# An LSTM over gathered neighbours: a third tile copied row by row, node order by partition, last unit in halves

## The edit

ScalarE copies two tiles of a pass, those of units 25 and 51, instead of one. Their rows are copied half a pass ahead of use: in units 26 to 49 of the pass before for unit 25, in units 0 to 23 for unit 51. The work comes in threes of units: a read of 16 places, then eight copies, then eight. GpSimd no longer gathers the tile of unit 25 in passes 1 to 7. SyncE reads 32 places at a time. A tile of nodes is now every 48th node instead of 128 in a row, so that a partition's nodes are contiguous in x and in the output. In the last step's last unit the cell, tanh, hidden state, projection and sum are done in two halves, and the projection of the third last unit comes after the products of the last one.

```diff
+SYNC_LOADED = 32
-    ACT_UNIT = sched.body - 1
+    ACT_UNITS = [2 * sched.width - 1, sched.body - 1]
...
-        act_rows = first_feat[:, 1, :]
+        act_rows = [normed[:, :, :].rearrange("p a d -> p (a d)"), first_feat[:, 1, :]]
...
+        def halves(i, k):
+            if sched.last_step(i, k) and k == LAST_UNIT:
+                return [slice(n0, n0 + W // 2) for n0 in HALVES]
+            return [slice(0, width(sched.group(k)))]
...
         def is_copied(i, k):
-            return k in (COPIED_UNIT, ACT_UNIT) and not (isinstance(i, int) and i == 0)
+            return k in (COPIED_UNIT, *ACT_UNITS) and not (isinstance(i, int) and i == 0)
...
-            xv = x[0:full_tiles * P, :].rearrange("(n p) d -> p n d", p=P)
+            xv = x[0:full_tiles * P, :].rearrange("(p n) d -> p n d", p=P)
+            outv = out[0:full_tiles * P, :].rearrange("(p n) d -> p n d", p=P)
+            tablev = table[0:full_tiles * P, :].rearrange("(p n) g -> p n g", p=P)
...
-                for r0 in range(COPIED_ROWS * s, COPIED_ROWS * (s + 1), LOADED):
+                for r0 in range(COPIED_ROWS * s, COPIED_ROWS * (s + 1), SYNC_LOADED):
...
-                for r0 in range(0, tail, LOADED):
+                for r0 in range(0, tail, SYNC_LOADED):
...
             def project(k):
...
+                if k == LAST_UNIT - 2:
+                    pe.wait_ge(cand_active, sched.unit(final, LAST_UNIT) + 1)
...
-            for s in range(STEPS):
-                for n, first in enumerate((0, TAIL_AT)):
-                    r0, k0 = COPIED_ROWS * s + LOADED * n, sched.width * s + first
-                    copy_work[k0] = ("read", r0, r0 + LOADED)
-                    for m in range(LOADED // TPG):
-                        copy_work[k0 + 1 + m] = ("issue", r0 + TPG * m, r0 + TPG * (m + 1))
+            for n, k0 in enumerate((HALF, 0)):
+                for r0 in range(0, P, LOADED):
+                    k = k0 + 3 * (r0 // LOADED)
+                    copy_work[k] = ("read", n, r0, r0 + LOADED)
+                    copy_work[k + 1] = ("issue", n, r0, r0 + LOADED // 2)
+                    copy_work[k + 2] = ("issue", n, r0 + LOADED // 2, r0 + LOADED)
...
-                    act.wait_ge(rows_used, sched.full(i - 1, ACT_UNIT) + 1)
+                    act.wait_ge(rows_used, sched.full(i - n, ACT_UNITS[n]) + 1)
...
             def new_cell(i, k):
...
-                nc.vector.tensor_tensor(cell[:, g, 0:n], ps[:, 4 * buf + FORGET, 0:n], input_part[:, buf, 0:n], ALU.add
-                                        ).then_inc(cell_ready, 1)
+                for n in halves(i, k):
+                    nc.vector.tensor_tensor(cell[:, g, n], ps[:, 4 * buf + FORGET, n], input_part[:, buf, n], ALU.add
+                                            ).then_inc(cell_ready, 1)
```

More of the change, by code:

```diff
@@ L102, in lstm_gnn @@
     assert sched.group(COPIED_UNIT) * TPG + COPIED_TILE == COPIED_COLUMN
-    ACT_UNIT = sched.body - 1
-    assert sched.group(ACT_UNIT) * TPG + COPIED_TILE == ACT_COLUMN
+    ACT_UNITS = [2 * sched.width - 1, sched.body - 1]
+    assert all(sched.group(k) * TPG + COPIED_TILE == ACT_COLUMN for k in ACT_UNITS)
     assert STEPS * BIG % SLOTS == 0 and STEPS % 2 == 0
@@ L111, in lstm_gnn @@
     ROW = gates * 4
-    n_starts = n_steps + 2 * sched.passes
+    n_starts = n_steps + 3 * sched.passes
     tail_starts = nc.dram_tensor("tail_starts", (n_starts, P), I32, kind="Internal").ap()
@@ L184, in lstm_gnn @@
         copied_starts = sb("copied_starts", [1, P], I32)
-        act_starts = sb("act_starts", [1, P], I32)
+        act_starts = sb("act_starts", [1, 2, P], I32)
         cell = sb("cell", [P, GROUPS + 2, W])
@@ L251, in lstm_gnn @@
         copied_landed = sem("copied_landed")
-        act_starts_loaded = sem("act_starts_loaded")
-        act_landed = sem("act_landed")
+        act_starts_loaded = [sem(f"act_starts_loaded{n}") for n in range(2)]
+        act_landed = [sem(f"act_landed{n}") for n in range(2)]
         copies_cleared = sem("copies_cleared")
@@ L294, in first_bank, with projection_bank @@
             return INPUT if r == 1 else 4 * (first_units[r] % 2) + FORGET
+        LAST_UNIT = sched.body - 1
+        HALVES = [0, W // 2]
+        def halves(i, k):
+            if sched.last_step(i, k) and k == LAST_UNIT:
+                return [slice(n0, n0 + W // 2) for n0 in HALVES]
+            return [slice(0, width(sched.group(k)))]
+        def projection_bank(k, part=0):
+            bank = CAND if k == LAST_UNIT - 2 else (FORGET, INPUT)[part] if k == LAST_UNIT else OUTPUT
+            return 4 * (k % 2) + bank
         def is_copied(i, k):
-            return k in (COPIED_UNIT, ACT_UNIT) and not (isinstance(i, int) and i == 0)
+            return k in (COPIED_UNIT, *ACT_UNITS) and not (isinstance(i, int) and i == 0)
         def tail_copies(i, s):
@@ L334, in _, with store_tile @@
             sp.dma_start(w_lin_sb[:, :], w_lin_t).then_inc(weights_loaded, 16)
-            def store_tile(t, k, n):
+            def store_tile(t, k):
                 sp.wait_ge(table_row_ready, t + 1)
-                sp.dma_start(table[bass.ds(t * P, n), :], table_rows[0:n, k, :]).then_inc(table_stored[k], 16)
+                if isinstance(t, int) and t == full_tiles:
+                    sp.dma_start(table[full_tiles * P:n_tiles * P, :], table_rows[:, k, :]).then_inc(table_stored[k], 16)
+                else:
+                    sp.dma_start(tablev[:, bass.ds(t, 1), :], table_rows[:, k:k + 1, :]).then_inc(table_stored[k], 16)
             with sp.Fori(0, full_tiles // 4) as c:
                 for k in range(4):
-                    store_tile(4 * c + k, k, P)
-            store_tile(full_tiles, 0, P)
+                    store_tile(4 * c + k, k)
+            store_tile(full_tiles, 0)
             sp.wait_ge(tail_idx_scaled, 1)
@@ L376, in copy_rows @@
                     sp.sem_inc(tails_cleared, 1)
-                for r0 in range(COPIED_ROWS * s, COPIED_ROWS * (s + 1), LOADED):
+                for r0 in range(COPIED_ROWS * s, COPIED_ROWS * (s + 1), SYNC_LOADED):
                     copy_some(lambda a, b: copied_starts[:, a:b], lambda r: copied_rows[r:r + 1, :],
-                              r0, r0 + LOADED, copied_landed)
+                              r0, r0 + SYNC_LOADED, copied_landed)
             def copy_tail(i, s):
@@ L390, in copy_tail @@
                 sp.sem_inc(tails_cleared, 1)
-                for r0 in range(0, tail, LOADED):
+                for r0 in range(0, tail, SYNC_LOADED):
                     copy_some(lambda a, b: row_starts[:, buf, a:b], lambda r: tail_rows[r:r + 1, buf, :],
-                              r0, min(r0 + LOADED, tail), tail_landed[buf])
+                              r0, min(r0 + SYNC_LOADED, tail), tail_landed[buf])
             def load_steps(i):
@@ L415, in _ @@
                 g = sched.group(k)
-                n0, t0 = g * W, g * TPG
+                t0 = g * TPG
+                if k == sched.width - 1:
+                    for part, first in enumerate(HALVES):
+                        t1, c = t0 + first // P, TPG // len(HALVES)
+                        sp.wait_ge(out_ready, k + 1 + part)
+                        sp.dma_start(outv[:, t1:t1 + c, :], x_sb[:, t1:t1 + c, :]).then_inc(out_stored, 16)
+                    continue
                 sp.wait_ge(out_ready, k + 1)
                 if g < BIG:
-                    sp.dma_start(out[n0:n0 + W, :].rearrange("(n p) d -> p n d", p=P), x_sb[:, t0:t0 + TPG, :]
-                                 ).then_inc(out_stored, 16)
-                else:
-                    sp.dma_start(out[n0:n_nodes, :], x_sb[0:tail, full_tiles, :]).then_inc(out_stored, 16)
-            sp.wait_ge(out_stored, 16 * GROUPS)
+                    sp.dma_start(outv[:, t0:t0 + TPG, :], x_sb[:, t0:t0 + TPG, :]).then_inc(out_stored, 16)
+                else:
+                    sp.dma_start(out[full_tiles * P:n_nodes, :], x_sb[0:tail, full_tiles, :]).then_inc(out_stored, 16)
+            sp.wait_ge(out_stored, 16 * (GROUPS + len(HALVES) - 1))
         @block.gpsimd
@@ L554, in project @@
             def project(k):
-                g, bank = sched.group(k), 4 * (k % 2) + OUTPUT
-                pe.wait_ge(h_computed, sched.unit(sched.passes - 1, k) + 1)
+                g = sched.group(k)
+                final = sched.passes - 1
+                if k == LAST_UNIT - 2:
+                    pe.wait_ge(cand_active, sched.unit(final, LAST_UNIT) + 1)
+                if k < LAST_UNIT:
+                    pe.wait_ge(h_computed, sched.unit(final, k) + 1)
                 for j in range(TPG if g < BIG else 1):
                     m = P if g < BIG else tail
+                    if k == LAST_UNIT and j * P in HALVES:
+                        pe.wait_ge(h_computed, sched.unit(final, k) + 1 + HALVES.index(j * P))
+                    part = sum(j * P >= n0 for n0 in HALVES) - 1 if k == LAST_UNIT else 0
```

(108 more changed lines are left out.)

## The computation

```python
h = jnp.maximum(_layernorm(x, axis=-1), 0.0)
seq = h[dst].reshape(6250, 32, 128)
def step(carry, x_t):
    h, c = carry
    gates = x_t @ w_ih.T + h @ w_hh.T + b          # b = b_ih + b_hh
    i, f, g, o = jnp.split(gates, 4, axis=-1)
    c = sigmoid(f) * c + sigmoid(i) * tanh(g)
    h = sigmoid(o) * tanh(c)
    return ((h, c), None)
(h, _), _ = jax.lax.scan(step, (h0, h0), jnp.swapaxes(seq, 0, 1))
return x + h @ w_lin.T + b_lin
```

## Where the time went without the edit

| what | value |
|---|---|
| time, median of 3 (lowest to highest) | 1944.66 us (1944.25 to 1945.55) |
| profiled execution: its time, its span | 1945.94 us, 1944.1 us |
| busy: PE, DVE, ACT, POOL | 1869.8, 1352.0, 1397.4, 1441.9 us |
| mean granted TensorE clock | 0.994 of full |
| ACT tanh of the cell, L761: count, busy, idle before | 416, 252.1 us, 460.4 us (454.6 of it for DVE's cell) |
| row copies by SyncE: tail rows, copied rows | 3286, 896 |
| row copies by ScalarE | 896 |

### Its profile

How to read it: one execution, slowest core, us unless ns; L and a number is a source line. 1 busy time by engine, 2 the same in 40 slices (tenths; PEclk the granted TensorE clock), 3 DMA queues, 4 the chain that set the end, 5 groups by cost and what they waited for, 6 DMA issues and landing times.

```text
span 1944.1 us, 44270 instructions
## 1 busy us (share of the span) xinstructions
PE 1869.8 (96%) x11166; PEld 1551.8 (80%) x11166; DVE 1352.0 (70%) x2382; ACT 1397.4 (72%) x2565; POOL 1441.9 (74%) x1529
## 2 busy tenths in 40 slices
PE   8999999999999999999999999999899999999998
PEld 3478888888788888888878888788787888888787
DVE  8877777667676676666767676667576676667665
ACT  5876777777677776777767777677676777777765
POOL 6777777777777777777777777777777777777773
PEclk9999999999999999999999999999999999999999
DMA  9777777777777777777777777777777777777775
GB/s 292 234 205 214 208 217 218 218 217 218 219 217 219 218 216 220 218 217 217 218 218 219 217 218 218 219 217 217 218 218 219 217 217 217 218 219 216 218 227 164
DMA packets 155097, 424.18 MB, mean 218 GB/s; under 512 B 35266, under 2 KB 48036, under 8 KB 154812
## 3 DMA queue, kind: packets, MB, share of 16 engines
q0 software_dynamic: 119536, 389.91, 68.1%
q1 hardware_dynamic: 33320, 29.03, 4.9%
q10 hardware_dynamic: 1956, 2.11, 0.4%
HBM read 404.85 MB, written 16.07 MB: 217 GB/s over the span
## 4 chain that ended last, share of the span: by engine, by line
SPq 33%; DVE 20%; issue 19%; ACT 13%; PE 8%; POOL 5%; DMA 3%; ACTq 1%; DVEq 0%; POOLq 0%
SPq L367 24%; SPq L363 7%; DVE cell L1071 6%; ACT cell L732 6%; DVE input_part L1056 5%; ACT ps L726 5%; DVE h_lo L1090 5%; POOL rows L472 5%; PE ps L610 3%; DVE ps L1064 2%; DMA gate_table<-rows 2%; PE ps L622 1%; PE ps L623 1%; PE ps L624 1%; ACT tanh_c L761 1%
## 5 line engine op out<-in xcount | busy, mean ns | idle before, releaser
L472 POOL DMA_INDIRECT rows<-gate_table,step_idx x1474 | 1394.4, 946 | 453.8 <-issue 436.7
L610 PE MATMUL ps<-ident,rows 128*128 128x128 f32 x5896 | 786.9, 274 | 37.0 <-DVE h_lo L1090 12.9
L610 PEld LDWEIGHTS ps<-ident,rows 128*128 128x128 f32 x5896 | 687.5, 141 | 156.6 <-issue 27.3
L726 ACT ACTIVATE ps<-ps,bias_cols 128x512 f32<-128x512 f32 (+1 forms) x1235 | 753.0, 637 | 36.1 <-PE ps L624 18.3
L622 PE MATMUL ps<-h_hi,w_hh_hi 128*128 128x512 f32 x1488 | 653.7, 439 | 0.0
L624 PE MATMUL ps<-h_hi,w_hh_lo 128*128 128x512 f32 x1488 | 589.2, 396 | 0.0
L623 PE MATMUL ps<-h_lo,w_hh_hi 128*128 128x512 f32 x1488 | 589.0, 396 | 0.0
L761 ACT ACTIVATE tanh_c<-cell 128x512 f32<-128x512 f32 (+1 forms) x416 | 252.1, 606 | 460.4 <-DVE cell L1071 454.6
L1085 DVE TENSOR_TENSOR ps<-ps,tanh_c 128x512 f32<-128x512 f32 x372 | 260.2, 699 | 280.3 <-ACT tanh_c L761 280.2
L1064 DVE TENSOR_TENSOR ps<-ps,cell 128x512 f32<-128x512 f32 (+1 forms) x403 | 268.5, 666 | 189.5 <-ACT ps L726 189.5
L624 PEld LDWEIGHTS ps<-h_hi,w_hh_lo 128*128 128x128 f32 x1488 | 280.5, 188 | 68.8
(11 more groups left out here) (65 smaller groups left out, 408.2 us busy)
## 6 DMA issues: line engine op xcount, KB each, us to landing
tail_rows<-gate_table SPq DMA_DIRECT2D x3286, 2.0 KB
rows<-gate_table,step_idx POOLq DMA_INDIRECT x1474
first_feat<-gate_table SPq DMA_DIRECT2D x896, 2.0 KB
first_feat<-gate_table ACTq DMA_DIRECT2D x896, 2.0 KB
gate_table<-rows SPq DMA_DIRECT2D x49, 256.0 KB
out<-x_sb SPq DMA_DIRECT2D x12, 256.0 KB
x_sb<-x SPq DMA_DIRECT2D x3, 768.0 KB, 10.1
step_idx<-steps SPq DMA_DIRECT2D x32, 24.5 KB, 3.3
```

The lines of the kernel that those rows point to most:

```text
L472: pool.indirect_dma_start(rows[:, slot, j, :], None, table, bass.IndirectOffsetOnAxis(ap=step_idx[:, s, g * TPG + j:g * TPG + j + 1].bitca ...
L610: last = nc.tensor.matmul(ps[:, base + q, j * P:j * P + m], src[:, q * hid:(q + 1) * hid], ident[0:m, 0:m], start=(j == 0), stop=first_ste ...
L726: return nc.scalar.activation(bank, bank, ACT.Sigmoid, bias=bias_cols[:, q:q + 1])
```

## Timing with the edit

New time over old: 1.0043, so close to no change.

The changed kernel takes 1952.67 us (median of seven, 1950.69 to 1956.28) against 1944.79 us (1944.25 to 1946.2) for the one before: a ratio of 1.0043, 95% interval 1.0034 to 1.0052. It is slower, by about 8 us: inside the stated range of 1922 to 1956 us, but on the other side of the kernel before. The profiled execution has a span of 1953.2 us against 1944.1, at a granted clock of 0.995 of full (0.994 before), so TensorE's clock is no part of it.

The account below looks back on a forecast made before the run. It took GpSimd's gathers to set the pace: 1944.7 less 8.8 for seven gathers, 2 for waits on ScalarE's tile and 3.5 for the end and loads of x gives about 1931 us, 8 in 10 between 1922 and 1956.

Parts of the forecast that it names:

- The term that it put at nothing, ScalarE's copies: Eight copies ahead of a tanh, 2.4 us, in 32 of a pass's 52 units; the sum held no loss for them.
- strongest rival: ScalarE's copies delay the tanh loop 0.4 us in each unit, 13 us a pass, time about 1970 us; slower given 0.26.
- Most of the copies' time lies under the output gate's own activation: On ScalarE ahead of each tanh: the reason for holding a delay by eight copies, 2.4 us, the less likely.
- GpSimd sets the pace, each gather taken out is 1.25 us at the end: GpSimd's 190 gathers fill a steady pass, 238.3 us; one fewer in each of seven passes saves 7 x 1.254 = 8.8 us.
- TensorE's own pass at 230.2 us: Between TensorE's two waits for the copied tile: 740.57 - 507.20 - 3.22 us, leaving it 7 us a pass to spare.
- The waits of 3.2 and 3.3 us for ScalarE's tile should go: Waits for copies issued until just before the tile's use; counting only where they held GpSimd up, 1 to 3 us.
- SyncE's queue is nearly full: A pass of 552 rows fills nearly 232 us of SyncE's queue; sixteen fewer reads keep it under the new 237 us.
- The end: Last unit's product and projection: halves and one projection moved behind it save an estimated 2.5 us.
- The start: Loads of x: larger pieces save about 1 us.

## Looking back

### Why the prediction was wrong

**The forecast was 1931 us, a gain of 0.7%; the kernel took 1952.67 us, a loss of 0.4%.** All that is not ScalarE's copies got shorter by 16.9 us, somewhat more than the sum had, though not where it had it: 9.7 us of that are stops behind SyncE's copies, which the sum did not count. The term that it put at nothing, ScalarE's copies, cost 26 us.

**The main cause.** ScalarE's program issues eight row copies in one go (a burst) between the output gate's activation and the tanh of the cell. At 0.32 us each that is 2.6 us (2.5 to 2.8 in the traces), and right after a tail, the short unit of 106 nodes in each step of 13 units, there are only about 2.1 from the first issue to the time at which the tanh is due. The tanh is on the loop that sets the pace, 4.57 us a unit: on ScalarE the tanh, the next candidate, the forget gate, the rounding of the hidden state and the input gate, one right behind the other, then the input part and the cell on VectorE, then the next tanh. So what the burst exceeds is lost. Over steps 2 to 30 the two intervals at the tail, from the tanh of the unit ahead of it to its own and on to the next unit's, rose from 203.84 to 229.80 us, 26 us, while all the rest of the span fell by 16.9. With ScalarE's reads and copies kept off the tail units, the tail intervals fell back to 203.4 us and the loss turned up at the next eight copies after the tail (5.31 us instead of 4.57); the kernel took 1947.95 us. With only the first four of each eight issued, and half of the two tiles' rows thereby left out, it took 1932.08 us and no interval was stretched; with six, 1934.04 us. That the length of the burst is what costs is shown by this. That the schedule put bursts at the tail itself costs the other 5 us, the difference between 1952.67 and 1947.95.

**Why only at the tail.** A full unit gives the burst 2.8 us and more once ScalarE runs 0.7 us behind TensorE, because the sum that releases the output gate is then ready early and the copies start while ScalarE's earlier activations still run. A tail ends that: its activations are short (0.3 us instead of 0.65), ScalarE catches up, and TensorE stands still until VectorE has freed its banks (45.8 us of such waits between 300 and 1900 us, 23.5 before). So every step pays once more. At the tail of step 25 TensorE's timeline after has the stop, which the kernel before does not have at this matmul:

```profile
1561.15 0.31 PE L649 MATMUL ps<-ident,tail_rows 106*128 106x106 f32 x1 [1.41 <-DVE h_lo L1138]
```

The forecast had named this side as its strongest rival, but with the wrong shape: 0.4 us in each of 32 units a pass, to 1970 us. The full units far from a tail are at most 0.08 us longer in the median; the loss is 0.9 us a step.

**Step by step.**

- "Most of the copies' time lies under the output gate's own activation": this step failed. It was true of four copies, 1.19 us. ScalarE's idle time ahead of a tanh is 1.1 us on average, and 2.6 us do not fit into 1.1 plus the 0.65 of the activation. That sum could be done from the numbers before, and it gives 0.8 us, close to the 0.74 to 0.92 measured at the first eight copies from a tail on. It would have been wrong everywhere else, where eight copies cost nothing: no number before told of ScalarE running behind. The average over 416 units also hid that the tail leaves 0.92 us before its tanh and 0.29 and 0.33 us activations to hide under.
- "GpSimd sets the pace, each gather taken out is 1.25 us at the end": right for the end of the kernel before, wrong for most of it. Its passes 1 to 4 ran in 233 to 234 us, faster than the 238.3 that 190 gathers need; TensorE lived on the eight slots' lead and waited for gathered rows only from about 1340 us on. The forecast put TensorE's own pass at 230.2 us, by taking a stop of 3.22 us off 233.4; there was no such stop (next point), so TensorE had under 4 us to spare and not 7. The gain is still real when nothing else is slower: with four copies the last gather begins at 1907.11 us instead of 1917.55, and the time is 12.9 us under the kernel before. In the changed kernel it begins at 1910.42 us, over 40 us before the end, and buys nothing. The estimate of 1931 us was thus close for a kernel whose copies fit (1932.08 us). Its last gather came 10.4 us earlier, against 8.8 for seven gathers; which part of the change gave the rest was not run alone.
- "The waits of 3.2 and 3.3 us for ScalarE's tile should go", worth 1 to 3 us: wrong reading. Those were the copies' times from issue to landing. TensorE had waited 0.27 and 0.38 us for them, and the intervals between the tanhs there were the usual 4.57 us. The real stops of that size begin some 10 us later, at the end of a pass, in the turn of the hardware loop. There the interval was 8.7 and 9.1 us at the end of passes 1 and 2, and 9.5 and 8.1 us after the change, with the rows of the tile there half a pass earlier. At the end of pass 6, which leaves the loop, it is 4.57 us in both kernels. Over all passes these intervals fell by 2.3 us; why was not tried. An extract of the timeline after at such a turn:

```profile
1242.82 0.66 ACT L766 ACTIVATE ps<-ps,bias_cols 128x512 f32<-128x512 f32 x1 [2.52 <-issue]
...
1243.99 0.69 DVE L1104 TENSOR_TENSOR input_part<-ps,cell 128x512 f32<-128x512 f32 x1 [3.65 <-issue]
```

  ScalarE and VectorE stand still with nothing to wait for that the profile shows. What holds them in that time was not tried, and stays open.
- "SyncE's queue is nearly full": right, though the forecast's 232 us a pass are too many: 552 rows at 0.32 us and 36 reads at about 1.28 come to 223, and SyncE does other work besides. In the kernel before SyncE never waited for TensorE to free the tail's rows; with reads of 32 places it did, for 39.0 us in all. The stops before unit 39 summed to 9.7 us above the usual 4.57 us an interval and are gone. Reads of 32 places alone, in the kernel before, removed them and gained nothing (1944.97 us), since GpSimd took up the time. The Trainium skill, *DMA: Bandwidth & Descriptors*, section "Issuing engines are not separate DMA queues", says that issuing from several engines saves only the sequencer's time to start them, "usually small relative to the DMA itself". Here that time is the whole matter: 0.32 us for each 2 KB row, on a sequencer that also feeds the activations.
- The end: 2.5 us were forecast, 3.0 measured (1.81 in the last step, 1.18 behind its last tanh). The start: 1 us forecast, 0.5 measured.

### What to carry to other kernels

Before work is put on an engine's queue ahead of an instruction on the pace-setting loop, compare the burst's length with the gap at the tightest unit, not the mean gap: split it to what fits (here four copies did, six all but did), or the excess is paid each time the schedule falls back into step. A stretched interval can move rather than vanish when the burst moves, so sum intervals by kind of unit over the whole run. An engine without gaps, like GpSimd here, need not set the pace now; compare its time a pass with the measured one, and when one of two near-equal limits is lifted expect the other to take the gain.

### What had not been expected of the hardware

- A read of places into registers is mostly a cost per place. On SyncE the median time between two copies is 0.32 us, 1.60 with a read of 16 between them (kernel before) and 2.49 with a read of 32 (after): a read of 32 costs 2.17 us against 2 x 1.28 for two of 16, so doubling it saves 0.39 us per 32 places.
- Larger runs made the issue of loads much cheaper. The four later loads of x, three of them of 768 KB, took SyncE 6.86 us to issue with 512 bytes in a run, and 1.84 us with all of a partition's rows side by side:

```profile
2.71 6.86 SPq L322 DMA_DIRECT2D x_sb<-x  x4
```

```profile
2.60 1.84 SPq L342 DMA_DIRECT2D x_sb<-x  x4
```

  The Trainium skill, *Perfetto Trace Analysis*, section "What "DMA-bound" means", says that the issuing engine's slices are descriptor generation and not data movement, and that large descriptors are what help; these two lines agree. The load of step indices right behind, which the change leaves alone, went from 2.87 to 0.82 us, so part of an issue's time hangs on the loads ahead of it; how much was not tried. GpSimd's first gather moved only from 6.00 to 5.84 us, since its indices were asked for ahead of these loads. How much of the 0.5 us at the start is due to the node order was not run alone.
